# Attention: the order of TensorE's steps, with the maxima spread around the scores and the weighted values in quarters

**Profile.** The page is one execution under the profiler, slowest core; times in us unless marked ns, Lnnn a source line. Parts: engine busy times, 40 slices in busy tenths (PEclk is TensorE's granted clock), DMA queues, the critical chain, the costliest instruction groups (busy, mean ns, idle before and its releaser), DMA issues.

```text
span 1950.3 us, 21214 instructions
## 1 busy us (share of the span) xinstructions
PE 1306.5 (67%) x6264; PEld 551.4 (28%) x6264; DVE 1404.1 (72%) x1847; ACT 892.0 (46%) x900; POOL 845.2 (43%) x368
## 2 busy tenths in 40 slices
PE   4658889988899689999835283652727447274433
PEld 2233333333333566767411020210202112020101
DVE  7476667767671523333168989989899898999997
ACT  3204555555557123233337264473734637355342
POOL 5500000000000100000068788887878787788885
PEclk9789999999999789999766586776967667585766
DMA  5540210210000000000062522425224251333420
GB/s 175 129 81 9 32 27 6 31 32 1 1 0 1 21 9 22 16 22 14 3 246 89 185 97 98 161 100 215 68 87 171 100 204 68 114 123 122 183 76 11
DMA packets 56560, 153.44 MB, mean 79 GB/s; under 512 B 8806, under 2 KB 16535, under 8 KB 56199
## 3 DMA queue, kind: packets, MB, share of 16 engines
q1 hardware_dynamic: 56506, 152.80, 24.0%
HBM read 127.80 MB, written 24.77 MB: 78 GB/s over the span
## 4 chain that ended last, share of the span: by engine, by line
DVE 17%; PE 12%; ACT 9%; issue 9%; POOL 4%; DMA 1%; SPq 0%; DVEq 0%; ACTq 0%; POOLq 0%
DVE m_decay L1414 10%; PE m_aside L1085 6%; DVE early L1414 3%; ACT m_decay L1281 2%; DVE m_prod L1436 2%; POOL xn L1335 2%; PE m_aside L1112 1%; ACT L1281 1%; PE m_aside L1120 1%; PE m_y L1143 1%; POOL early L1335 1%; DMA m_du_rep<-du_scr 1%; PE m_y L1153 1%; POOL m_prod L1345 1%; PE m_aside L1093 1%
## 5 line engine op out<-in xcount | busy, mean ns | idle before, releaser
L1335 POOL TENSOR_TENSOR xn<-m_du_rep,m_b_rep 128x1024 f32<-128x1024 f32 x171 | 423.3, 2490 | 388.9 <-DMA m_du_rep<-du_scr 330.6
L1153 PE MATMUL m_y<-m_prod,m_ysel 128*32 128x512 f32 x1024 | 204.4, 941 | 385.9 <-DVE m_prod L1436 385.9
L1281 ACT ACTIVATE m_decay<-m_delta_rep,m_neg_a 128x1024 f32<-128x1024 f32 x256 | 284.9, 1116 | 365.8 <-DVE m_prod L1436 325.8
L527 ACT ACTIVATE c_probs<-c_pst 128x1024 f32<-128x1024 f32 x256 | 259.6, 1024 | 204.5 <-PE c_pst L439 106.3
L1414 DVE TENSOR_TENSOR_SCAN m_decay<-m_decay,xn 128x1024 f32<-128x1024 f32 x128 | 292.7, 2287 | 20.1 <-ACT m_decay L1281 19.7
L1436 DVE TENSOR_TENSOR m_prod<-m_decay,m_c_rep 128x1024 f32<-128x1024 f32 x192 | 234.5, 1221 | 28.7 <-PE m_y L1153 11.7
L545 DVE CUSTOM_DVE_ANT_0 c_junk<-c_pmax,c_window 128x512 bf16<-128x512 f32 x256 | 176.9, 692 | 101.5 <-PE c_pmax L417 75.6
L417 PE MATMUL c_pmax<-c_kpack,c_qpack 114*128 (+1 forms) x512 | 203.8, 400 | 48.9 <-DVE c_mx L545 32.4
L1335 POOL TENSOR_TENSOR early<-m_du_rep,m_b_rep 128x1024 f32<-128x1024 f32 x85 | 211.0, 2483 | 34.2 <-DVE m_decay L1414 26.6
L404 POOL COPY c_v_cur<-v_all 128x256 f32 x8 | 3.2, 400 | 499.8 <-PE c_po L468 499.8
L439 PE MATMUL c_pst<-c_qpack,c_kpack 117*128 (+1 forms) x512 | 194.1, 391 | 26.7 <-DMA c_qpack<-c_neg_rows 16.8
(11 more groups left out here) (164 smaller groups left out, 1580.3 us busy)
## 6 DMA issues: line engine op xcount, KB each, us to landing
m_delta_rep<-delta_scr SPq DMA_DIRECT2D x64, 512.0 KB, 7.1
m_du_rep<-du_scr SPq DMA_DIRECT2D x64, 512.0 KB, 7.8
m_b_rep<-bc_scr SPq DMA_DIRECT2D x32, 512.0 KB, 3.9
m_c_rep<-bc_scr SPq DMA_DIRECT2D x32, 512.0 KB, 5.0
delta_scr<-m_delta SPq DMA_DIRECT2D x16, 512.0 KB, 2.6
du_scr<-m_soft SPq DMA_DIRECT2D x16, 512.0 KB, 3.0
c_qpack<-parts_scr SPq DMA_DIRECT2D x72, 64.0 KB
c_kpack<-parts_scr SPq DMA_DIRECT2D x72, 64.0 KB
```

What stands on the lines that cost most here:

```text
L527: act.activation(probs[:, j % 8, :], pst[:, j % 2, :], ACT.Exp).then_inc(s["exp_done"], 1)
L1153: mm = pe.matmul(y[D_PER * j:D_PER * (j + 1), cut(n)], ysel[:, :], prod[:, (QUADS * Q + j) % RING_P, cut(n)], start=False, stop=True, skip ...
L1281: act.activation(decay[:, U % 2, :], delta_rep[:, r, :], ACT.Exp, scale=neg_a[:, K // BATCH % 2, p:p + 1]).then_inc(s["exp_done"], 1)
L1335: pool.tensor_tensor(drive[U % 3], du_rep[:, r, :], b_rep[:, sg, :], ALU.mult).then_inc(s["drive_done"], 1)
```

**Starting point.**

- time, median of 3 runs: 1951.8 us (1947.17 to 1967.16)
- the profiled execution: its time, its span: 1952.07 us, 1950.3 us
- exponentials of attention, first and last start in the span: 152.0 us, 633.6 us
- TensorE products busy over the whole span: 1306.5 us (67%)
- VectorE, ScalarE busy over the whole span: 1404.1 us (72%), 892.0 us (46%)

**Reference program.**

```python
attn = jnp.einsum('bhqd,bhkd->bhqk', q, k) * SCALE
diff = pos[None, :] - pos[:, None]
diff = jnp.where(diff > 0, 0.0, diff)
attn = attn + diff[None, :, :] * slopes[:, None, None] * MAX_BIAS
w = jax.nn.softmax(attn, axis=-1)
out = jnp.einsum('bhqk,bhkd->bhqd', w, v)
```

**Modification.** Each step of the second pass issues one maximum product ahead of its wait for a free score buffer, then both score products, the three diagonal products, the remaining maximum products of the step, and one quarter (256 queries) of the weighted values of the block of keys before. Before, a maximum product stood between the two score products, and half (512 queries) of the weighted values stood behind every second step. The quarters of the last block stand behind the last step, as its halves did.

```diff
-        WEIGH_AT = (5, 7)
         LEAD = 30
...
             for j in range(32):
                 kt, h = j // 4, j % 4
+                n0, n1 = (64 * j // LEAD, 64 * (j + 1) // LEAD) if with_next and j < LEAD else (0, 0)
+                max_tiles(pe, g + 1, n0, min(n0 + 1, n1), False)
 
                 pe.wait_ge(s["exp_done"], g * 32 + (j + 1))
...
-                    if diag:
-
-                        for i in range(3):
-                            t = tri_parts[i][...]
-                            mm = pe.matmul(pst[:, j % 2, kt * P:(kt + 1) * P], identb[:, :], t, start=False, stop=True,
-                                           skip_group_check=True)
-                    if half == 0:
-                        max_tiles(pe, g + 1, n0, min(n0 + 1, n1), False)
+                for i in range(3):
+                    t = tri_parts[i][...]
+                    mm = pe.matmul(pst[:, j % 2, kt * P:(kt + 1) * P], identb[:, :], t, start=False, stop=True,
+                                   skip_group_check=True)
                 mm.then_inc(s["scores_ready"], 1)
                 max_tiles(pe, g + 1, n0 + 1, n1, False)
-                for half, at in enumerate(WEIGH_AT):
-                    if j >= at and (j - at) % 4 == 0:
-                        weigh(pe, g, (j - at) // 4, half)
-                if with_next and j == 31:
-                    turn_max(pe, g + 1)
-            for half in range(2):
-                if 4 * (QT - 1) + WEIGH_AT[half] >= 4 * QT:
-                    weigh(pe, g, QT - 1, half)
+                if j >= 4:
+                    weigh(pe, g, j // 4 - 1, j % 4)
+            if with_next:
+                turn_max(pe, g + 1)
+            for i in range(4):
+                weigh(pe, g, QT - 1, i)
...
-        def weigh(pe, g, kt, half):
-            if half == 0:
+        def weigh(pe, g, kt, i):
+            if i == 0:
                 pe.wait_ge(s["exp_done"], g * 32 + (4 * kt + 6))
...
+            at = slice(i * 2 * P, (i + 1) * 2 * P)
             for h in range(HEADS_PER_GROUP):
-                mm = pe.matmul(po[32 * h:32 * h + 32, half * HALF:(half + 1) * HALF], v_cur[:, kt, h, :],
-                               probs[:, 4 * (kt % 2) + h, half * HALF:(half + 1) * HALF],
-                               start=(kt == 0), stop=(kt == QT - 1))
-            if half == 1:
+                mm = pe.matmul(po[32 * h:32 * h + 32, at], v_cur[:, kt, h, :], probs[:, 4 * (kt % 2) + h, at],
+                               start=(kt == 0 and i % 2 == 0), stop=(kt == QT - 1), skip_group_check=True)
+            if i == 3:
                 mm.then_inc(s["pv_done"], 1)
```

More of the change, by code:

```diff
@@ L431, in second_pass @@
                 kt, h = j // 4, j % 4
+                n0, n1 = (64 * j // LEAD, 64 * (j + 1) // LEAD) if with_next and j < LEAD else (0, 0)
+                max_tiles(pe, g + 1, n0, min(n0 + 1, n1), False)
                 pe.wait_ge(s["exp_done"], g * 32 + (j + 1))
                 k = kpack[:, bass.ds(ring, 1), h, kt * P:(kt + 1) * P].rearrange("r o k -> r (o k)")
-                n0, n1 = (64 * j // LEAD, 64 * (j + 1) // LEAD) if with_next and j < LEAD else (0, 0)
                 for half in range(2):
@@ L440, in second_pass @@
                                    skip_group_check=diag)
-                    if diag:
-                        for i in range(3):
-                            t = tri_parts[i][:, bass.ds((g % HEAD_GROUPS) * HEADS_PER_GROUP + h, 1), :].rearrange("p o q -> p (o q)")
-                            mm = pe.matmul(pst[:, j % 2, kt * P:(kt + 1) * P], identb[:, :], t, start=False, stop=True,
-                                           skip_group_check=True)
-                    if half == 0:
-                        max_tiles(pe, g + 1, n0, min(n0 + 1, n1), False)
+                for i in range(3):
+                    t = tri_parts[i][:, bass.ds((g % HEAD_GROUPS) * HEADS_PER_GROUP + h, 1), :].rearrange("p o q -> p (o q)")
+                    mm = pe.matmul(pst[:, j % 2, kt * P:(kt + 1) * P], identb[:, :], t, start=False, stop=True,
+                                   skip_group_check=True)
@@ L460, in weigh @@
-        def weigh(pe, g, kt, half):
-            if half == 0:
+                if j >= 4:
[6 more added lines that the diff above has]
+            if i == 0:
                 pe.wait_ge(s["exp_done"], g * 32 + (4 * kt + 6))
-            if kt == 0 and half == 0:
+            if kt == 0 and i == 0:
                 pe.wait_ge(s["v_ready"], g + 1)
```

**Outcome.** Run time went down by 0.9%.

The changed kernel takes 1935.96 us in the median of 9 runs (1925.28 to 1946.65), the kernel before 1950.04 us (9 runs). The ratio of the two sets of runs is 0.991, 95% interval 0.9882 to 0.9939: 17.5 us less, between 12 and 23 (the two medians alone are 14.1 us apart). The profiled execution took 1946.65 us, with a span of 1944.9 us; it is the slowest of the nine, so the length of the attention stage in it says more than its whole span.

The account below looks back on a forecast made before the run. The prediction took TensorE's waits for VectorE, from bunched maxima and weighted values, as the limit. Steps of 1.62 us against 1.82 save 0.20 x 26 x 7 = 36 us, less a few at edges: 1919 us, range 1898 to 1944.

Parts of the forecast that it names:

- idle about 0.45 us in every two steps: Score pass of the attention stage: TensorE idles some 0.45 us in two steps of 3.65 us, waiting for VectorE.
- one remedy: Score pass: a maximum before and one behind each step's scores, then 0.5 us of weighted values; 1.62 us a step.
- The new step: Regular score-pass step with two maxima: 1.62 us in all, against 1.82 before the change.
- The sum: Work in a new step: products 0.88 us, triangles 0.17, and a quarter; 1.62 us in all.
- 0.07 us on a quarter of 0.50: Weighted values in each step: half of 1.00 us plus an estimated 0.07 for twice as many instructions.
- The 26 steps that were counted: About 26 of 32 steps in each of seven groups, with exactly two maxima, save 0.20 us each: 36 us.
- The last group: Last group of the attention stage: it has no maxima and gains nothing.
- The strongest other side: Weighted values bound by issue or weight loads: quarter 0.9 us, step 1.95, kernel about 1976 us; slower had chance 0.07.
- The first quarter's need of the exponential of the step just before: Softer edges in the score pass: this dependence takes back a few microseconds of the gain.

**Why the prediction was right, and the gain half as large.**

**What was forecast.** The prediction put the changed kernel at 1919 us, 33 us less than before, in a range from 1898 to 1944. It took 1935.96 us, 17.5 us less by the ratio of the runs (0.991). The direction and the range came true; the outcome that was called the most likely, faster by over 1% with a chance of 0.70, did not: by the ratio the kernel is 0.9% faster, and its interval reaches from 0.6 to 1.2%.

**The direction and its reason.** The prediction said that TensorE stood idle about 0.45 us in every two steps because the maxima wait for VectorE. That holds. A buffer of maxima comes back from VectorE 1.50 us after its product began; in the kernel before, the same buffer was filled by these two products:

```profile
500.95 0.38 PE L417 MATMUL c_pmax<-c_kpack,c_qpack 114*128 x1
...
502.45 0.39 PE L417 MATMUL c_pmax<-c_kpack,c_qpack 114*128 x1 [0.29 <-DVE c_mx L545]
```

(The row counts 0.29 us of idle time from the modelled end of the record before; by the distances between starts it is 0.45.) In the old order a step without weighted values has only about 1.05 us of work for TensorE, so it waited; the step behind it, with 1.00 us of weighted values, had time to spare that was of no use. With a quarter behind every step each takes 1.71 us, longer than the buffer is away, and the wait is gone: TensorE's waits for VectorE fell from 19.2 + 3.6 to 5.1 us between 210 and 580 us of the trace.

**The main cause.** It is the division of the weighted values over all steps, and to a smaller part the even spacing of the maxima (with the diagonal products moved along). Of the 3.3 us that a group gained (63.25 to 59.91 us, the shortest group of each trace, both at the full granted clock), the quarters alone, with the maxima in their old places, brought 2.0 (61.23 us); the new places alone, with the halves kept, brought 1.1 (62.12 us). The ratios of the whole kernel are 0.994, 0.9977 and, with both, 0.991. The prediction named both as one remedy and did not ask which of them acts. The spread helps in the four steps of a group with three maxima, one of which took 2.56 us with the quarters alone and 2.32 us with both, and in the first step with a quarter (2.18 and 1.72 us).

**The term that was mis-sized.** The new step was put at 1.62 us, against 1.82: 0.20 us x 26 x 7 = 36 us. It takes 1.71, and 0.11 x 26 x 7 is 20 us. The sum had 0.22 us from the second maximum to the weighted values, but TensorE is held there for 0.32. That gap was in the trace before, too, from 503.06 to 503.37 us, behind every second step; the sum overlooked it, and the change doubles it. The other part of the price, 0.07 us on a quarter of 0.50, had the right size, but by luck: it was put down to twice as many instructions, and the number of instructions turned out to cost nothing (below). A contiguous block of weighted values costs 0.10 us ahead of it and 0.14 us within it or behind it, on top of its columns (two times 0.57 less 1.00), 0.24 us in all. A group has 14 more of them in quarters, since the four of the last block of keys stand together, as its halves did. So 0.45 us of idle time per two steps was exchanged for 0.24 us of new cost.

**The count of steps.** The 26 steps that were counted are those with exactly two maxima, and the count fits by luck as well. Four of them, at the start of a group, have no weighted values and did not gain (their starts lie 1.34, 1.50, 1.52 and 1.51 us apart before the change, 1.37, 1.52, 1.50 and 1.47 after it); the four steps with three maxima, which were left out of the count, did.

**The term that was missed.** The last group, which has no maxima and no wait to remove, was said to gain nothing. It pays: 40.51 to 43.96 us, near the 14 x 0.24 = 3.4 us of its extra blocks. With halves put back in that group alone it took 40.49 us.

**Whose cost it is.** With the same small instructions, two quarters back to back behind every second step, a block of 16 held TensorE for 1.01 us, as eight larger ones did, and the shortest group took 62.20 us, as with halves in the same places (62.12). So the cost goes with the change of kind and not with the number of instructions. Nor is the 0.10 us ahead of a block the change from 16-bit to 32-bit operands. Before the stage, in the trace of the kernel before, maxima alternate with 32-bit products of full width:

```profile
118.71 0.39 PE L417 MATMUL c_pmax<-c_kpack,c_qpack 114*128 114x512 bf16 x1 [0.21 <-DVE c_mx L548]
118.71 0.86 PEld L497 LDWEIGHTS c_po<-w_ffn,c_probs 128*128 128x128 f32 x6
118.94 0.83 PE L497 MATMUL c_po<-w_ffn,c_probs 128*128 128x128 f32 x6
119.61 0.92 PE L417 MATMUL c_pmax<-c_kpack,c_qpack 114*128 114x512 bf16 x2
```

The 32-bit products start 0.23 us behind the maximum, with no gap. What remains different about the weighted values is that they use the array in four strips of 32 columns. The Trainium skill, in "TensorEngine Tiling (Array Packing)", section Key Properties, says that changing the tiling mode drains TensorE. The 0.24 us a block agrees with that rule, though no run here changed the strips themselves, so this last step is argued and not shown. The loads of the weights (PEld) leave a second reading open. The load of the full-width products began 0.23 us ahead of them, at 118.71 us. At both edges of a block of weighted values the load begins only with its product, at 503.37 and, for the scores behind the block, at 504.37 us:

```profile
503.06 0.38 PE L417 MATMUL c_pmax<-c_kpack,c_qpack 114*128 x1
...
503.37 0.16 PEld L468 LDWEIGHTS c_po<-c_probs,c_v_cur 128*32 128x32 f32 x8 [0.27 <-issue]
...
504.37 0.10 PEld L439 LDWEIGHTS c_pst<-c_qpack,c_kpack 117*128 x1 [0.84 <-issue]
```

A load of 0.10 us on either side that is not hidden would be most of the 0.24 us. Whether it is the cause, or itself a result of the change of mode, no run here separates.

**What did not happen.** The strongest other side, a quarter of 0.9 us bound by issue or weight loads, did not come: it took 0.57. The first quarter's need of the exponential of the step just before cost nothing that shows in a regular step. And TensorE does set the step now: with two of three diagonal products left out, 0.11 us of TensorE's work a step, the groups fell from 60.82 to 57.41 us.

**Reading busy shares.** Between the evictions of the first and the seventh group TensorE was busy 342.8 us before the change and 343.1 us after it, although the six groups took 383 and 365 us. Over the whole span its busy time even rose, from 1306.5 to 1321.2 us, but 8.7 us of this lie behind the stage, where the code is the same. The Trainium skill, in "Trainium Kernel Development and Optimization", section Performance Expectations, calls matmul busy time a bad metric for how close a kernel is to its limit, because matmuls are pipelined. This trace agrees: the record of a maximum lasts 0.38 us and the next product starts 0.22 us behind it, so it was the distances between starts that told the work from the waits.

**What to carry to other kernels.**

When two engines pass tiles through a pair of buffers, compare the time that a buffer is away with the shortest step, not with the mean: work that comes in lumps makes short steps wait and gives long ones slack that is lost. Here, splitting the lump evenly over the steps removed the wait. But price each new block first, from the gaps on both sides of an old one, and keep the large block wherever there is no wait to remove.

**What the runs showed of the hardware.**

TensorE's clock falls at some group boundaries. In the kernel before, TensorE idled 2.02 us up to 534.06 us for the DMA of the maxima, and then products of 512 columns started 0.43 us apart rather than 0.22 until about 537.6 us; the granted clock from 532 to 538 us was 0.72 (the lower level, 1.2 GHz, in place of 2.4 GHz for a part of it). The wait alone does not decide it: behind an idle time of 2.05 us up to 470.84 us, products started 0.22 us apart at once, at a granted clock of 1.00. Groups that begin at the lower level were 0.8 us longer or more: 64.0 to 64.7 us at a granted 0.97 against 63.25 at 1.00 before the change, 60.7 to 61.8 against 59.9 after it. Which groups it meets differs within one execution and between executions, and it is a part of what blurs effects of one microsecond.
